# First batch's tokens read once, into the residual rows, and transposed from there

**Profiler page.** One profiled execution on the slowest core, in us unless ns is written; L12 is line 12 of the kernel. 1 busy time (PEld: TensorE's weight loads), 2 busy tenths in 40 slices (PEclk: granted clock), 3 DMA queues, 4 the chain that ended last, 5 costly groups with the idle time before them and its releaser, 6 DMA issues.

```text
span 833.2 us, 19778 instructions
## 1 busy us (share of the span) xinstructions
PE 755.8 (91%) x5787; PEld 434.4 (52%) x5788; DVE 477.5 (57%) x1466; ACT 466.1 (56%) x882; POOL 320.4 (38%) x445
## 2 busy tenths in 40 slices
PE   6888999999999999999999789999999999999930
PEld 3322333433333433333432224988999999999920
DVE  1565565687765687765687885356543333332334
ACT  2577758558658658658657675433343434434317
POOL 2131131141546141546141474234655443344435
PEclk9899999999999999999999999999999999999975
DMA  8000900001003001003001114577999888888758
GB/s 214 1 2 18 334 4 2 1 25 54 33 20 129 1 17 62 33 21 103 1 9 45 40 40 168 136 210 169 258 264 259 224 217 205 216 201 220 164 133 299
DMA packets 75293, 94.74 MB, mean 114 GB/s; under 512 B 9712, under 2 KB 54608, under 8 KB 75088
## 3 DMA queue, kind: packets, MB, share of 16 engines
q1 hardware_dynamic: 60528, 74.82, 29.0%
q0 software_dynamic: 13296, 17.83, 11.6%
q10 hardware_dynamic: 1392, 1.12, 0.5%
HBM read 66.34 MB, written 27.41 MB: 113 GB/s over the span
## 4 chain that ended last, share of the span: by engine, by line
PE 72%; DVE 9%; ACT 6%; issue 4%; DMA 4%; POOL 3%; SPq 1%; DVEq 0%; ACTq 0%; POOLq 0%
PE scores L695 16%; PE scores L780 14%; PE scores L791 14%; PE acc L715 11%; ACT p_sb L831 4%; PE scores L629 3%; PE misc L646 3%; DVE p_sb L1120 2%; PE misc L623 2%; PE scores L768 2%; DMA x_scratch<-x_in,dest 2%; PE misc L634 2%; PE misc L603 1%; DVE fst L1325 1%; POOL expert_in_scratch L1361 1%
## 5 line engine op out<-in xcount | busy, mean ns | idle before, releaser
L831 ACT ACTIVATE p_sb<-scores 128x1024 f32<-128x1024 f32 (+3 forms) x384 | 295.2, 815 | 144.8 <-PE scores L695 144.7
L1120 DVE TENSOR_SCALAR p_sb<-p_sb 128x1024 f32<-128x1024 f32 (+3 forms) x384 | 226.9, 604 | 110.7 <-ACT p_sb L831 107.3
L1342 POOL TENSOR_SCALAR_AFFINE_SELECT p_sb<-p_sb 128x256 f32<-128x256 f32 x256 | 111.7, 449 | 318.0 <-DVE p_sb L1120 318.0
L695 PE MATMUL scores<-heads 32*128 32x512 f32 (+3 forms) x1536 | 179.4, 535 | 22.2 <-ACT p_sb L831 19.4
L1394 POOL DMA_INDIRECT x_scratch<-x_in,dest x71 | 110.2, 1552 | 150.4 <-DMA x_scratch<-x_in,dest 77.2
L932 ACT ACTIVATE x_t<-scores,b_t 128x128 f32<-128x128 f32 x284 | 81.2, 368 | 148.2 <-PE scores L780 139.4
L715 PE MATMUL acc<-p_sb,v_aug 128*17 128x512 f32 (+3 forms) x1536 | 161.0, 491 | 0.0
L780 PE MATMUL scores<-x_t,w_sb 128*128 128x128 f32 x1136 | 139.4, 276 | 0.4 <-ACT x_t L923 0.4
L791 PE MATMUL scores<-w_sb,x_t 128*128 x568 | 135.3, 381 | 0.2 <-ACT x_t L932 0.2
L780 PEld LDWEIGHTS scores<-x_t,w_sb 128*128 128x128 f32 x1136 | 133.3, 193 | 0.7 <-ACT x_t L923 0.6
L1273 DVE TENSOR_TENSOR x_t<-scores,b_sb 128x256 f32<-128x256 f32 x71 | 30.2, 425 | 153.3 <-PE scores L791 129.2
(11 more groups left out here) (168 smaller groups left out, 559.8 us busy)
## 6 DMA issues: line engine op xcount, KB each, us to landing
w_sb<-in_L_ffn_W_dram SPq DMA_DIRECT2D x79, 512.0 KB, 4.4
kr<-expert_in_scratch SPq DMA_DIRECT2D x36, 130.0 KB
latent<-expert_in_scratch SPq DMA_DIRECT2D x35, 130.0 KB, 3.2
x_in<-in_L_attn_x_dram SPq DMA_DIRECT2D x16, 256.0 KB, 4.5
z<-in_L_attn_x_dram SPq DMA_DIRECT2D x4, 1024.0 KB, 5.6
x_scratch<-z SPq DMA_DIRECT2D x4, 1024.0 KB, 4.5
p_sb<-x_scratch SPq DMA_DIRECT2D x8, 512.0 KB, 7.5
out_dram<-p_sb SPq DMA_DIRECT2D x8, 512.0 KB, 3.0
```

The lines of the kernel that those rows point to most:

```text
L695: mm = nc.tensor.matmul(scores[:, SCORES_AT[b, u + j // 2] % S_SLOTS, j % 2, o:CHUNK], heads[rows, g % 2, 1, kt * P:(kt + 1) * P], heads[r ...
L831: nc.scalar.activation(p_sb[:, u % P_SLOTS, :, o:CHUNK], scores[:, SCORES_AT[b, u] % S_SLOTS, :, o:CHUNK], ACT.Exp, scale=SCALE).then_inc( ...
L1120: nc.vector.tensor_scalar(pp, pp, EXP_LO, EXP_HI, ALU.max, ALU.min).then_inc(s_clip, 1)
L1342: nc.gpsimd.affine_select(out=pp, in_=pp, compare_op=ALU.is_ge, fill=0.0, base=0, pattern=[[0, 2], [1, P]], channel_multiplier=-1).then_in ...
```

**Timings so far.**

- time, median of 3: 834.38 us (832.4 to 836.15)
- the profiled execution's own time: 834.98 us
- its span: 833.2 us
- granted TensorE clock, mean: 0.976
- TensorE busy: 755.8 us, 91%
- VectorE busy: 477.5 us, 57%
- ScalarE busy: 466.1 us, 56%
- GpSimd busy: 320.4 us, 38%
- TensorE's share of the chain that ended last: 72%
- first token load (x_in), 16 issues: 256.0 KB each, 4.5 us to landing
- second token load (z), 4 issues: 1024.0 KB each, 5.6 us to landing

**Computes.**

```python
c_q, c_kv = x @ W_DQ, x @ W_DKV
Qc, Qr = c_q @ W_UQ, rope(c_q @ W_QR)          # per head: 16 and 8 wide
Kc, Kr, V = c_kv @ W_UK, rope(x @ W_KR), c_kv @ W_UV
w = softmax(where(causal, clip(Q @ K.T, -80, 80), -inf) / sqrt(24))
x = layernorm(x + (w @ V) @ W_O)
p, i = top_k(softmax(x @ Wg), 2)               # 8 experts
x = layernorm(x + sum_k p_k * (relu(x @ W1[i_k] + b1[i_k]) @ W2[i_k] + b2[i_k]))
```

**Modification.** The first batch's four token tiles are loaded straight into the rows of `z` slot 0, all four issued first on SyncE's queue and each with a semaphore of its own. The transposes of the first batch read them there, and `x_in` serves only the later batches. The separate 1 MB load of `z` for the first batch is gone. In the prologue all four transposes stand before the first down projection.

```diff
-PROLOGUE = [("x_t", 0), ("x_t", 1), ("c_t", 0), ("x_t", 2), ("x_t", 3), ("kr", 0), ("c_t", 1), ("kr", 1),
+PROLOGUE = [("x_t", 0), ("x_t", 1), ("x_t", 2), ("x_t", 3), ("c_t", 0), ("kr", 0), ("c_t", 1), ("kr", 1),
             ("proj", 0), ("kr", 2), ("proj", 1)]
...
+        s_z0 = [sem(f"first_rows_loaded{m}") for m in range(4)]
...
-                for m in range(2):
-                    sp.dma_start(x_in[:, m], x_tiles[m]).then_inc(s_xin[m], 16)
+                for m in range(4):
+                    sp.dma_start(z[:, 0, 2 * m:2 * m + 2, 0:D], x_tiles[m]).then_inc(s_z0[m], 16)
...
-                    sp.dma_start(z[:, b % 2, :, 0:D], x_batch[b]).then_inc(s_z, 16)
+                    if b >= 1:
+                        sp.dma_start(z[:, b % 2, :, 0:D], x_batch[b]).then_inc(s_z, 16)
...
-                x_in_load(0, 2)
-                x_in_load(0, 3)
                 sp.dma_start(wuv[LAT:P], w_uv).then_inc(s_later, 16)
...
                     if kind == "x_t":
-                        pe.wait_ge(s_xin[n % 2], (b * 2 + n // 2 + 1) * 16)
+                        rows = z[:, 0, 2 * n:2 * n + 2] if b == 0 else x_in[:, n % 2]
+                        if b == 0:
+                            pe.wait_ge(s_z0[n], 16)
+                        else:
+                            pe.wait_ge(s_xin[n % 2], (b * 2 + n // 2 - 1) * 16)
                         for dt in range(DT):
                             for t in range(2):
                                 mm = nc.tensor.transpose(misc[:, (dt * 2 + t) * P:(dt * 2 + t + 1) * P],
-                                                         x_in[:, n % 2, t, dt * P:(dt + 1) * P], ident[:])
+                                                         rows[:, t, dt * P:(dt + 1) * P], ident[:])
...
                     elif kind == "wo":
-                        dve.wait_ge(s_z, (b + 1) * 16)
+                        if b == 0:
+                            dve.wait_ge(s_z0[n], 16)
+                        else:
+                            dve.wait_ge(s_z, b * 16)
```

**Effect.** The kernel needs nearly the same time, 0.40% less.

| | before | changed kernel |
|---|---|---|
| time, median (first set) | 834.37 us (20 executions) | 830.69 us (20) |
| ratio to before, 95% interval | | 0.9960 (0.9946 to 0.9974) |
| time, median (second set) | 834.46 us (21) | 830.19 us (12) |
| ratio to before, 95% interval | | 0.9939 (0.9913 to 0.9964) |
| the profiled execution: time, span | 834.98, 833.2 us | 829.1, 827.4 us |

The change is worth 3.7 us in the first set and 4.3 us in the second, where 1.4 us were forecast.

What follows compares the result with a forecast made beforehand. TensorE was taken to bound the prologue, the first 23 us, with everything behind it shifted alike. 834.4 us less 1.9 of idle time plus 0.5 of later start gave 833.0 us, range 830.4 to 835.7.

Steps and rivals of the forecast that it cites:

- a gain of over 0.5%: Whole kernel: faster by over 0.5% given a chance of 0.12; within 0.5% 0.81, slower by over 0.5% 0.07.
- The four idle pieces: Prologue, TensorE: waits of 0.68 us before the first down projection, 0.21 and 0.21 for tokens, 0.77 before the rotated key vanish.
- The added tokens would delay TensorE's start by 0.5 us: Prologue start: 512 KB of tokens ahead of the head weights share engines full at 236 GB/s with the constants; 0.5 us lost.
- The head weights would come at 13.6 us, just in time: Prologue loads: 512 KB at 236 GB/s, 2.2 us, moves their landing from 11.4 to about 13.6 us, before VectorE's rotated-key work.
- The forecast's way to the slow side: Prologue: weights land later still, VectorE holds the rotated key; start 1 us late plus 1 us stall gives 836 us.
- The work does not shrink; the slow start of TensorE is paid either way: Prologue, TensorE: the down projection takes 3.43 us early and 1.98 us later; slow start remains in either order, nothing counted.
- The 1 MB load that falls away was waited for by nobody: First batch's separate load of z: nothing waited for it, so its removal was given no term in the sum.

**Why the prediction's mechanism held and its size was too small.**

The main cause: with the four token tiles requested at once and all four transposed first, TensorE no longer pauses between its first transpose and its second down projection. The pauses were 1.87 us of idle time, and an estimated 1.0 us more hung on them. The way from the first transpose to the second down projection took 9.60 us in the kernel before and 7.41 and 6.65 us in two traces of the changed one. Everything behind it, to the first attention scores, took 7.57 us in both, so the scores started at 23.02 us before and at 20.51 and 19.69 us after. The time fell from 834.37 to 830.69 us (ratio 0.9960, 0.9946 to 0.9974) in one set and from 834.46 to 830.19 us in another, and by 3.4 us between executions of equal granted clock. The forecast was 833.0 us, a gain of 1.4 us, which is less than half of what was measured. The first median lies at the low end of the forecast's range (830.4 to 835.7 us), the second just below it, and a gain of over 0.5%, as the second set has, had been given a chance of 0.12. Two terms were off, and both to the same side.

- **The four idle pieces, 1.87 us, would go.** Right. They were waits of 0.68 and 0.77 us for ScalarE's copies and twice 0.21 us for tokens, and the traces of the changed kernel have none of them.
- **The added tokens would delay TensorE's start by 0.5 us.** This term had the wrong sign. The changed kernel started at 5.53 and 5.47 us, the kernel before at 5.85 us. The down weight landed 3.70 us after its issue, against 4.03. The forecast took 236 GB/s for what full DMA engines move; the changed kernel moved 316 GB/s in the same stretch. The starts scatter, over 5.47 to 6.25 us in five traces with four token tiles up front and over 5.85 to 6.93 us in three with two, so no delay is seen, and whether the earlier start is the change's doing or chance stays open. The tokens go over SyncE's queue and the down weights over ScalarE's. By the Trainium skill, page "DMA: Bandwidth & Descriptors", section "Queues, rings and completion order", each DMA engine takes turns between the queues that have work for it, so that what one queue holds does not stand ahead of the other's. The trace fits that: the four token loads were issued between 0.84 and 2.85 us on the one queue, and the weight whose load began at 1.78 us on the other was not held up.
- **The head weights would come at 13.6 us, just in time.** They were used at 11.76 us, 0.35 us later than before and not 2.2. There was slack. The forecast's way to the slow side, a start 1 us late and then VectorE held by late weights for 1 us, did not occur; its price of 836 us did not follow from its own terms either, as 834.4 less the 1.9 us gained plus 2 us is 834.5 us.
- **The work does not shrink; the slow start of TensorE is paid either way, so nothing was counted for it.** This is the second term that was off. The work up to the second down projection, idle time left out, took 7.73 us before (9.60 less 1.87) and 7.41 and 6.65 us after, with the same instructions. That the slow start is paid either way held in the first pair of traces: single matmuls reached full speed at about 11.4 us before and 11.2 us after, and since eight more of the transposes fell into the slow time, they cost more after and not less, about 0.8 us. What had been left out are the ends and restarts around each idle piece. A transpose takes 0.42 us while slow, but the next one starts 0.21 us after it, so that only ahead of a pause its last 0.2 us show; behind three of the four pauses, the first matmul is followed 0.06 to 0.16 us later than the others. Summed over the four idle pieces of before, single matmuls give an estimate of 1.0 us for this. With some 0.2 us less for the first down projection the net comes near the 0.32 us from 7.73 to 7.41. In the second trace of the changed kernel full speed came at about 9.6 us, which gives the rest, down to 6.65 us; why it came sooner there is not shown. The Trainium skill, page "TensorE: Matmul & The Clock Gate", section "What's actually happening", has the array's clock gated by how busy it has been recently, from 1.2 GHz when idle to 2.4 GHz when busy. The durations agree, at about double in the first microseconds; the granted clock in the profile does not show it and reads 1.00 there.
- **The 1 MB load that falls away was waited for by nobody.** Right: put back as a load that nobody reads, it gave 829.72 us beside 830.19 us for the changed kernel on the same chip. An earlier set with that load had given 833.27 us, without the changed kernel beside it; its trace has a token tile that landed late, before the extra load was issued, and why is not known.

With the measured sizes the sum comes out: 1.87 us of idle time, 0.32 to 1.08 us of quicker work and 0.32 to 0.38 us of earlier start are the 2.51 and 3.33 us that the scores moved in the two traces. The medians differ by about 1 us more than that. The executions of the changed kernel had a slightly higher mean granted clock, 0.9783 against 0.9773; a half-clock stretch of 6.5 us cost 2.6 us, so 0.001 of mean clock is an estimated 0.7 us. The rest can be the scatter of the prologue from one execution to the next, of which the kernel before has one trace and the changed kernel two; this is not shown.

Neither half of the change does it alone, which the forecast did not ask. The early loads with the old order took 833.93 us (ratio 0.9987, 0.9961 to 1.0013), and its trace still has the waits for ScalarE's copies (0.68 and 0.80 us). The new order with the old loads took 837.05 us (ratio 1.0039, 1.0004 to 1.0074); TensorE then idles for 3.24 us until the third tile lands.

One reading of the profile would have misled. Before and after, the two profiled executions differ by 5.8 us. Of this 2.6 us are a stretch at half clock from 25.4 to 31.9 us which that one execution of before had. Of eight traces, of the two kernels and their variants, one other has it at the same place, and that is the changed kernel with the unused load put back, the first time; most of the others have such a stretch elsewhere. Between executions of equal mean clock the gain is 3.4 us all the same. So the 2.6 us are mostly a property of that pair of traces. Whether the change makes an early stretch rarer is not shown: the two traces that have it started their first scores at 23.0 and 23.1 us, the six that do not at 19.7 to 24.8 us.

**What to carry to other kernels.**

In a prologue, request everything that the first matmuls need before anything else, and order the work so that no short wait for another engine stands between the first matmuls; a pause there costs itself and also the end of the matmul ahead of it and the restart behind it, here an estimated 0.25 us for each. Take order and loads as one change and try them together, since each was worth nothing or less alone. Do not read the speed of a slow start from one group of matmuls when the new order changes what stands ahead of that group. When two traces differ by more than the region that was changed, compare executions at equal granted clock before giving the rest a cause.

**What the runs showed of the hardware that was not expected.**

- The same four down-projection matmuls took between 2.23 and 3.78 us as TensorE's early work, and 1.98 us later, while the profile's granted clock read 1.00 throughout. In the first 12 us of these traces the durations, and not the clock column, tell TensorE's speed. Full speed came between 9.6 and 14.9 us by the same reading of single matmuls, and in two executions of one kernel at 9.6 and 11.2 us.
- Stretches of reduced clock moved from place to place between executions: within 24 to 32 us, 60 to 80 us, 330 to 340 us, 460 to 480 us or 560 to 580 us, and one of eight traces had none of them. The one at 25 us lasted 6.5 us and cost 2.6 us.
- Two more 256 KB token loads ahead of the head weights did not delay the down weights on the other queue (3.70 us to landing, 4.03 before), and delayed the use of the head weights by only 0.35 us; the rate between 4 and 8 us rose from 236 to 316 GB/s.
